# A loop over batches written out in full, and the semaphore increments of three carriers left out

## What was changed

The loop is gone: all engines get the code of b = -2 to 16 one after the other, each wait compares with a constant, and each address is a constant. The increments of three carrier semaphores, which nobody waits for, are gone too. They stood between a wait and the instruction or the second wait behind it, in the loop and outside it. The calculations, their order on each engine, and the waits themselves stay.

```diff
-def run_batches(eng, batch):
-
-    for b in range(-2, 2):
+def run_batches(batch):
+
+    for b in range(-2, B + 1):
         batch(b)
-    with eng.Fori(2, B - 2) as b:
-        batch(b)
-    for b in range(B - 2, B + 1):
-        batch(b)
...
 def present(n):
-    return not isinstance(n, int) or 0 <= n < B
+    return 0 <= n < B
...
 def wait(eng, sem, value):
 
-    if isinstance(value, int) and value <= 0:
+    if value <= 0:
         return
     eng.wait_ge(sem, value)
-
-
-def apart(eng, carrier):
-
-
-    eng.sem_inc(carrier, 1)
...
                 sp.wait_ge(stack_hi, 64 * (k + 1))
-                apart(sp, sync_carrier)
                 sp.dma_start(stack[again:again + DH, g, :, :], stack[0:DH, g, :, :]).then_inc(stack_in, 16)
...
-                apart(dve, dve_carrier)
-                yield step(vec.reduce_sum(tile_idx[:, bass.ds(n, 1), r:r + 1], picked[:, :], X_AXIS))
+                yield step(vec.reduce_sum(tile_idx[:, n:n + 1, r:r + 1], picked[:, :], X_AXIS))
...
                 step(gp.tensor_tensor(tmp, tmp, src, ALU.mult))
-                apart(pool, pool_carrier)
                 step(gp.tensor_scalar(tmp, tmp, -0.5, 1.5, ALU.mult, ALU.add))
```

More of the change, by code:

```diff
@@ L175 @@
 ROUTE_STEPS = 17
-def run_batches(eng, batch):
-    for b in range(-2, 2):
-        batch(b)
-    with eng.Fori(2, B - 2) as b:
-        batch(b)
-    for b in range(B - 2, B + 1):
+def run_batches(batch):
+    for b in range(-2, B + 1):
         batch(b)
 def preparing(b, t, slot):
-    return isinstance(b, int) and b == -1 and t == slot
+    return b == -1 and t == slot
 def present(n):
-    return not isinstance(n, int) or 0 <= n < B
+    return 0 <= n < B
 def wait(eng, sem, value):
-    if isinstance(value, int) and value <= 0:
+    if value <= 0:
         return
     eng.wait_ge(sem, value)
-def apart(eng, carrier):
-    eng.sem_inc(carrier, 1)
 def build(nc, io):
@@ L399, in build @@
         masked = sem("masked")
-        dve_carrier = sem("dve_carrier")
-        pool_carrier = sem("pool_carrier")
-        sync_carrier = sem("sync_carrier")
         fin_vec = sem("fin_vec")
@@ L594, in batch @@
                         sp.wait_ge(base_ready, n * R + r + 1)
-                        apart(sp, sync_carrier)
                         sp.dma_start(out_rows[n, r], back_h[:, r, :]).then_inc(base_out, 16)
-                    first = isinstance(b, int) and b == -2
+                    first = b == -2
                     if t == IDS_SLOT and present(b + 2) and not first:
                         sp.wait_ge(rows_in, 64 * (b + 2))
-                        apart(sp, sync_carrier)
                         sp.dma_start(token_ids[:, :], x_ids[b + 2]).then_inc(ids_in, 16)
@@ L604, in batch @@
                         sp.wait_ge(spilled, 64 * (b + 1))
-                        apart(sp, sync_carrier)
                         wait(sp, base_out, 64 * b)
-                        apart(sp, sync_carrier)
                         for r in range(R):
                             sp.dma_start(back_h[:, r, :], out_rows[b, r]).then_inc(back_in, 16)
-            run_batches(sp, batch)
+            run_batches(batch)
             sp.wait_ge(spilled, 64 * B)
@@ L649, in unit @@
                     elif name[0] in "QKV":
-                        if isinstance(n, int) and n == 0 and j == 0:
+                        if n == 0 and j == 0:
                             pe.wait_ge(weight_lo, "QKV".index(name[0]) + 1)
@@ L688, in batch @@
                         prepare()
-                    if isinstance(b, int) and b == 0 and t == 0:
+                    if b == 0 and t == 0:
                         pe.wait_ge(setup_vec, 8)
@@ L747, in _ @@
             pe.wait_ge(front_in, 16 * FRONT_LOADS)
-            run_batches(pe, batch)
+            run_batches(batch)
             pe.wait_ge(route_vec, ROUTE_STEPS * R * B)
@@ L893, in batch @@
                         prepare()
-                    if isinstance(b, int) and b == -2 and t in WEIGHT_SLOT:
+                    if b == -2 and t in WEIGHT_SLOT:
                         weight_parts(WEIGHT_SLOT.index(t))
@@ L928, in _ @@
             act.wait_ge(front_in, 16 * FRONT_LOADS)
-            run_batches(act, batch)
+            run_batches(batch)
             act.wait_ge(base_out, 64 * B)
@@ L1129, in pick @@
                 oh = onehot[:, r % 2, :]
[L1130 to L1135, removed]
+                yield step(vec.reduce_sum(slices[:, n:n + 1, r, :], xf[:, r % 2, :].rearrange("p (t j) -> p j t", j=DS), X_AXIS))
+                yield step(vec.tensor_reduce(tok_ext[:, 0:1], slices[:, n:n + 1, r, :], X_AXIS, ALU.max))
+                yield step(vec.tensor_reduce(tok_ext[:, 1:2], slices[:, n:n + 1, r, :], X_AXIS, ALU.min))
                 yield step(vec.tensor_scalar(off_mask[:, :], oh, 1.0, BIG, ALU.subtract, ALU.mult))
@@ L1196, in batch @@
                         biases()
-                    if isinstance(b, int) and b == -2 and t in WEIGHT_SLOT[0:2]:
+                    if b == -2 and t in WEIGHT_SLOT[0:2]:
                         weight_rest(WEIGHT_SLOT.index(t))
@@ L1202, in _ @@
             dve.wait_ge(front_in, 16 * FRONT_LOADS)
-            run_batches(dve, batch)
+            run_batches(batch)
             chain_end = [0]
@@ L1294, in gather @@
                 pool.wait_ge(ids_in, 16 * (n + 1))
-                if not isinstance(n, int) or n > 0:
+                if n > 0:
                     pool.wait_ge(front_mm, 7 * (n - 1) + 1)
                     pool.wait_ge(sel_exp, 2 * (n - 1) + 1)
-                apart(pool, pool_carrier)
                 for t in range(KT):
@@ L1397, in prepare @@
                 pool.wait_ge(const_in, 16 * CONST_LOADS)
-            run_batches(pool, batch)
+            run_batches(batch)
             pool.wait_ge(base_out, 64 * B)
```

## The computation

```python
x = emb_table[sequences] * sqrt(128) + positional_encoding          # B, T = 16, 512
x = transpose(x, (0, 2, 1))
xc = conv1d(x, conv_w) + conv_b                                     # kernel 3
h = concatenate([softpos(x, spos0), softpos(xc, spos1)], axis=1)    # (16, 512, 512)
z = layernorm(h)
q, k, v = z @ Wq.T + bq, z @ Wk.T + bk, z @ Wv.T + bv
weights = softmax(einsum('bhqd,bhkd->bhqk', q, k) / 32 ** 0.5)      # 16 heads of 32
h = h + einsum('bhqk,bhkd->bhqd', weights, v) @ Wout.T + bout
xf = layernorm(layernorm(h)) * gamma + beta
tile_idx = argmax(tile_scores inside the best cluster)              # 64 tiles of 8 columns
x_slice = take_along_axis(xf, DIMS[tile_idx])
mn, mx = minimum and maximum of x_slice over all tokens of a tile
out = h + scatter(spline(x_slice, mn, mx, tile_idx))
```

## Where the time went without the edit

| what | value |
|---|---|
| time, median of 3 runs | 2325.38 us (2318.38 to 2331.51) |
| the profiled execution's own time | 2323.93 us |
| its span, first to last instruction | 2322.1 us, 36499 instructions |
| PE (TensorE matmul) busy | 1966.6 us, 85% |
| DVE (VectorE) busy | 1632.9 us, 70% |
| ACT (ScalarE) busy | 1549.7 us, 67% |
| POOL (GpSimd) busy | 761.6 us, 33% |
| mean granted TensorE clock | 0.908 of full speed |
| chain that ended last | PE 53%, DVE 16%, issue 13%, ACT 12% |

### Profiler output for the unedited kernel

One profiled execution on the slowest core, in us unless ns is written; L12 is line 12 of the kernel. 1 busy time (PEld: TensorE's weight loads), 2 busy tenths in 40 slices (PEclk: granted clock), 3 DMA queues, 4 the chain that ended last, 5 costly groups with the idle time before them and its releaser, 6 DMA issues.

```text
span 2322.1 us, 36499 instructions
## 1 busy us (share of the span) xinstructions
PE 1966.6 (85%) x8044; PEld 1138.7 (49%) x8044; DVE 1632.9 (70%) x3402; ACT 1549.7 (67%) x3892; POOL 761.6 (33%) x1188
## 2 busy tenths in 40 slices
PE   4899899899989899898988898898999898982870
PEld 2555555555555455555554555455555555521650
DVE  5566777777686777777786867777776877685660
ACT  3687877677676778677776768676776777770100
POOL 2102333241424233232424232332424232344377
PEclk7999999999999999999999999999999998986555
DMA  3433333424241423333242414333242414120012
GB/s 134 102 89 83 96 92 80 105 64 119 51 105 50 111 70 95 90 81 101 54 114 55 111 53 107 81 80 104 65 118 51 107 56 103 49 72 18 1 2 2
DMA packets 120261, 181.45 MB, mean 78 GB/s; under 512 B 42896, under 2 KB 46864, under 8 KB 115984
## 3 DMA queue, kind: packets, MB, share of 16 engines
q1 hardware_dynamic: 108816, 175.32, 29.5%
q0 software_dynamic: 11264, 4.46, 1.9%
HBM read 43.60 MB, written 34.34 MB: 34 GB/s over the span
## 4 chain that ended last, share of the span: by engine, by line
PE 53%; DVE 16%; issue 13%; ACT 12%; POOL 3%; SPq 1%; DVEq 1%; DMA 1%; ACTq 0%; POOLq 0%
PE ps_u L629 14%; PE ps_u L680 9%; PE ps_v L732 8%; PE ps_t L719 8%; PE ps_m L703 7%; ACT ps_m L876 5%; DVE minus_max L1168 3%; DVE slices L1131 2%; ACT prob L915 2%; POOL out_h L1407 2%; PE ps_u L623 2%; PE ps_u L661 2%; ACT sel L814 2%; ACT qk_hi L851 1%; DVE tile_score L1101 1%
## 5 line engine op out<-in xcount | busy, mean ns | idle before, releaser
L1168 DVE TENSOR_REDUCE minus_max<-ps_m 128x1 f32<-128x512 f32 x1024 | 693.3, 686 | 309.4 <-PE ps_m L703 295.6
L876 ACT ACTIVATE ps_m<-ps_m,minus_max 128x512 f32<-128x512 f32 x1024 | 684.0, 668 | 201.9 <-DVE minus_max L1168 199.4
L915 ACT ACTIVATE prob<-ps_t 128x512 f32<-128x512 f32 x1024 | 601.3, 600 | 268.7 <-PE ps_t L719 220.7
L703 PE MATMUL ps_m<-k_stack,q_stack 96*128 96x512 f32 x1024 | 513.1, 502 | 66.3 <-ACT ps_m L876 65.7
L719 PE MATMUL ps_t<-q_stack,k_stack 98*128 98x512 f32 x1024 | 463.5, 459 | 55.5 <-ACT prob L915 40.2
L719 PEld LDWEIGHTS ps_t<-q_stack,k_stack 98*128 98x128 f32 x1024 | 197.6, 193 | 382.9 <-issue 259.8
L732 PE MATMUL ps_v<-prob,v 128*32 128x512 f32 x2048 | 313.9, 645 | 0.2 <-DVE attn_t L1068 0.2
L703 PEld LDWEIGHTS ps_m<-k_stack,q_stack 96*128 96x128 f32 x1024 | 204.2, 200 | 174.8 <-ACT ps_m L876 108.4
L680 PE MATMUL ps_u<-wo,attn_t 128*128 128x512 f32 x512 | 256.5, 596 | 3.6 <-DVE attn_t L1068 3.6
L876 ACT ACTIVATION_READ_ACCUMULATOR ps_m<-ps_m,minus_max 128x1 f32 x1024 | 216.4, 211 | 0.0
L1362 POOL TENSOR_TENSOR xf<-xf,gamma 128x512 f32<-128x512 f32 x64 | 83.3, 1301 | 405.9 <-DVE xf L1055 405.9
(11 more groups left out here) (195 smaller groups left out, 3206.8 us busy)
## 6 DMA issues: line engine op xcount, KB each, us to landing
q_stack<-qk_hi SPq DMA_DIRECT2D x256, 64.0 KB, 2.0
q_stack<-qk_lo SPq DMA_DIRECT2D x256, 64.0 KB, 2.0
q_stack<-q_stack SPq DMA_DIRECT2D x64, 256.0 KB, 3.0
k_stack<-qk_hi SPq DMA_DIRECT2D x256, 64.0 KB, 2.0
k_stack<-qk_lo SPq DMA_DIRECT2D x256, 64.0 KB, 2.0
k_stack<-k_stack SPq DMA_DIRECT2D x64, 256.0 KB, 3.4
recip<-recip_rows SPq DMA_DIRECT2D x256, 64.0 KB, 2.3
back_h<-out_h SPq DMA_DIRECT2D x64, 256.0 KB, 3.3
```

The lines of the kernel that those rows point to most:

```text
L703: mm(bank, q_stack[0:SCORE_ROWS, sg, i, qt * P:(qt + 1) * P], k_stack[0:SCORE_ROWS, sg, i, :], start=True, stop=True).then_inc(max_mm, 1)
L876: a(bank, bank, ACT.Exp, bias=minus_max[:, g % 2, s:s + 1], accum_out=exp_sum[:, g % 2, s:s + 1]).then_inc(exp_sum_ready, 1)
L915: a(prob[:, i, :], ps_t[:, i % 2, :], ACT.Exp).then_inc(prob_ready, 1)
L1168: vec.tensor_reduce(minus_max[:, mg % 2, k:k + 1], stream_bank(step), X_AXIS, ALU.max, negate=True).then_inc(max_ready, 1)
```

## A guess before measuring

TensorE, busy 85% of the span, was taken to bound the batches. Jumps 51.7 us and register arithmetic 12 us make 63.7 us; with 2 us for carriers, 2325.4 - 66 = 2259 us, range 2243 to 2279.

## Measured

Faster: a run takes 3.4% less time than it did.

The kernel after takes 2245.61 us (median of 4 runs, 2242.03 to 2246.7) against 2325.05 us before. The ratio is 0.9656, with a 95% interval of 0.9627 to 0.9685: 79 us faster. The prediction was 2259 us, with a range of 2243 to 2279.

What follows compares the result with a forecast made beforehand.

Steps and rivals of the forecast that it cites:

- The jump back: End of each loop iteration over batches 2 to 13: 4.7 us each, eleven times, 51.7 us saved.
- The register arithmetic: Ahead of the waits in the looped batches: 1.0 us a batch, 12 us in twelve.
- The fear that straight code would have to be fetched at a cost: Twelve written-out batches: each stands 6 us or longer for code fetch, ending at 2340 us; chance of slower 0.02.
- the carriers: Semaphore increments, most on VectorE, GpSimd and SyncE, off TensorE's path: 2 us in all from removing them.
- the head, batches 14 to 16 and the tail stay as they are: Parts outside the loop: claimed unchanged, with no gain.

## Looking back

### Why the prediction was right

The kernel after is 79.4 us faster (2325.05 to 2245.61 us), and the main cause is that the eleven jumps back of the loop are gone: about 48.5 us of it, by a loop with ten jumps fewer that saved 44.1 us in the same twelve batches. The forecast had this mechanism and its size. It missed 13 us elsewhere, and these happened to lie within its range.

The prediction compared parts of the kernel before, from a line that comes once per batch: a batch in its loop (129.0 us), the last iteration, which has no jump behind it (124.3 us), and a batch that was written out already (123.3 us). It took the difference of the first two for the jump back and that of the last two for the register arithmetic, the instructions that work out what each wait compares with.

**The jump back** was put at 4.7 us, eleven times, 51.7 us. With a loop of two passes in place of twelve, the twelve batches took 1499.2 in place of 1543.3 us: 4.4 us for each of ten jumps, 48.5 in eleven. Within that kernel the batch with the one jump took 129.4 us and the others 124.5, which is 4.9. ScalarE is the engine that matters most. With ScalarE alone in the loop the twelve batches took 50.3 us more than with all engines written out (1526.1 against 1475.8), and the kernel 2297.5 against 2245.6 us; with ScalarE alone written out only 11.4 us were left (1490.0 against 1478.6). In the records of the first jump ScalarE stands twice: its next instruction comes 2.7 us after its branch, and the one that its next score needs 2.2 us after that. The score starts after 4.2 us in which ScalarE waited for nothing that the profile shows, and TensorE, which writes the scores into two banks by turns, stands behind it for 2.7 us there and for 3.5 us at a later jump. VectorE has only the first kind of gap, 2.9 us, and with ScalarE alone written out that cost little. That ScalarE's second gap is what makes its jump dear is argued from this and not shown, and no record tells what it waits for there.

**The register arithmetic** was put at 1.0 us a batch, 12 us in all. With the jumps nearly all gone and the arithmetic kept, a batch took 124.5 us, against 123.2 with constants: 1.3 us. Over twelve batches it is 1499.2 - 4.4 - 1478.6 = 16.2 us, or 13.2 against another kernel of constants with carriers (a loop of one pass, 1481.6 us). That the forecast came so near is in part luck. It rests on two single intervals, and single intervals of the written-out kernels differ by more than 1 us: in the second profile of the kernel after, with no arithmetic left, the same two are 123.4 and 124.3 us. Jumps and arithmetic together were forecast at 63.7 us and came to 64.7 us (1543.3 - 1478.6).

**The fear that straight code would have to be fetched at a cost** for every batch didn't come true. The twelve batches took 123.0 us each, no more than the 123.3 us of the one that was written out before.

**The term that was mis-sized is what lies outside the loop's own cost**: the carriers, put at 2 us, and "the head, batches 14 to 16 and the tail stay as they are". The carriers are semaphore increments that nobody waits for; they stood between a wait and the instruction behind it. The gain was 79.4 us and not 66, and this is where nearly all of the 13 us lie. By the spans of single executions, the twelve batches took 1478.6 us with the carriers and 1475.8 without (1472.9 in the second profile), 2.8 us that are no clearer than the noise, and 10.9 us came behind the loop. Of these:

- 2.7 us is the routing of the last batch, where TensorE has nothing left to do and VectorE's chain sets the end. TensorE's wait for the last tile minimum is 49.7 us in the kernel before and 47.0 us after:

```profile
PEld ps_m L752 <- DVE tile_min L1140: 49.7, 1, 49.7
```

```profile
PEld ps_m L732 <- DVE tile_min L1114: 47.0, 1, 47.0
```

The five kernels with the carriers all have 49.5 to 49.8 us there, looped or not, and the three runs without them 47.0. The price of one carrier is seen in VectorE's chain. Before, with a carrier between the wait and the instruction:

```profile
2144.31 1.06 DVE L1131 TENSOR_REDUCE slices<-xf 128x8 f32<-128x512 f32 x1
2145.51 0.16 DVE L1133 TENSOR_REDUCE tok_ext<-slices 128x1 f32<-128x8 f32 x1
2145.82 0.16 DVE L1135 TENSOR_REDUCE tok_ext<-slices 128x1 f32<-128x8 f32 x1
```

After, without it:

```profile
2071.85 1.06 DVE L1107 TENSOR_REDUCE slices<-xf 128x8 f32<-128x512 f32 x1
2072.95 0.16 DVE L1108 TENSOR_REDUCE tok_ext<-slices 128x1 f32<-128x8 f32 x1
2073.14 0.16 DVE L1109 TENSOR_REDUCE tok_ext<-slices 128x1 f32<-128x8 f32 x1
```

From start to start 1.20 us became 1.10, and 0.31 became 0.19: about 0.1 us for each carrier. The written-out kernel with the carriers put back has the 1.20 and the 0.31 again, so it is the carriers and not the loop.

- 3.0 us is the stretch from the last tile minimum to the first scatter, 30.7 us before and 27.7 after. Nothing of the change lies in it. What differs is TensorE's clock, in the kernel before and then in the kernel after:

```profile
2155.60:2186.00 30.40, 28.96 (x137) 22.84 (x138) 16.23 (x42) 9.09 (x16) 0.02 (x1) 0.67 0.00 1
```

```profile
2082.50:2109.90 27.40, 25.60 (x137) 20.37 (x138) 16.26 (x42) 8.69 (x16) 0.04 (x1) 0.75 0.00 1
```

TensorE had waited 49.7 us before it in the one and 47.0 us in the other, both times at 0.56 of full speed on the mean. Both runs of the kernel after have the short stretch, but the kernel with ScalarE alone in the loop, which has the short wait too, has the long one (30.6 us). So the link from the shorter wait to the better clock is argued, not shown.

- The rest, 5.2 us, is 1.6 us in batches 14 and 15, 1.3 us in the last projection (neither has a cause shown), 2.2 us in the scatters and 0.1 us behind them. The scatters took 132.6 us in the profiled execution before and 130.0 to 131.5 us in all the others, with and without carriers: a difference of one execution, not of the change.

How much the carriers cost in all stays open within some microseconds. With them the written-out kernel had a ratio of 0.9699, without them 0.9656 and 0.9676, which is 5 to 10 us, with intervals that overlap.

### What to carry to other kernels

Compare the intervals of a line that comes once per iteration: the last pass of the loop has no jump back, and the difference gives the price of a jump before anything is built. It was 4.7 us by that and 4.4 to 4.9 in the runs. A difference of 1 us between two single intervals is within their noise here. Look for the engine that starts late behind its branch and feeds the busiest one, and follow it up to its first piece of work and not only to its next instruction. That one engine written out got 62 of the 72 us that writing out all of them did, with the carriers kept, and a loop of two passes over six batches got 48 us. A small cost on an engine that isn't the limit still counts at the end of a kernel, where the limit moves to it: here the carriers of the last batch, 0.1 us for each of those read, came to 2.7 us.

### What was not expected of the hardware

- A jump back costs far more than its branch, and how much depends on the length of the body. With a body of one batch the branches of 45 to 63 ns are followed by 2.7 us until the next instruction on ScalarE, 2.9 us on VectorE and 0.3 us on GpSimd. With a body of six batches GpSimd has 3.3 us too, and no engine less than 3.0. The Trainium skill lists about 108 ns for a compare-and-branch in "Advanced Engine Details and Errata", section "Control Flow Timing"; the records here show less for the branch on these engines, and the cost is in what follows it.
- The first instruction behind a jump can be followed by a second gap: 2.2 us on ScalarE and 3.2 us on TensorE, at the first jump of the loop of twelve passes. Its cause stays open.
- The register arithmetic of the waits is not hidden behind the engines' work. TensorE's sequencer did 1368 such operations of about 32 to 37 ns in the loop, and ScalarE's 432; together with the other engines' they cost 1.3 us in a batch of 123 us. The operations for TensorE's and ScalarE's waits, in the kernel before:

```profile
L201 PEldq ALU_OP  x1272: 32/32/36, 326.4 to 1865.4; - x182
...
L201 ACTq ALU_OP  x360: 35/38/38, 326.9 to 1863.6; - x180
...
L201 PEldq FUSED_REGOPS  x96: 37/37/51, 325.9 to 1837.1; - x96
L201 ACTq FUSED_REGOPS  x72: 37/44/57, 331.3 to 1853.2; - x72
```

- A loop over a register that can have a single value leaves no register arithmetic in the program: 29773 instructions against 29758 with constants. It can't be used to price the arithmetic.
